# Turned results on all 128 partitions, written by pairs of 64-column products

## Chip, cores, metric

One Trainium2 chip, one core. The metric is the device time of one execution in microseconds (us); lower is better.

## The reference, cut to what matters

The input x is (1, 16, 2048, 2048) float32. It is normalised in 8 groups of channels, goes through a layer that knows only row, column and diagonal structure, and is added back:

```
out = x + sum over 15 basis terms(gn(x), weights[15, 16, 16]) + sum(bias)
```

Two of the 15 terms are full size: one mixes the channels of x[c, r, s] (weights 8), the other the channels of the transposed map x[c, s, r] (weights 6). The other 13 need only the diagonal, the row sums, the column sums and totals, and are spread along rows, along columns, over the whole map or on the diagonal. So each output element needs x[:, r, s], x[:, s, r], a value of its row, one of its column, and on the diagonal one more.

## The kernel before

**Statistics.** For each channel, 16 tiles of 128 rows x 2048 (1 MB) are loaded by SP (L277) into `tiles`, which is the second half of `turned`; VectorE (L588 to L601), ScalarE (L404 to L412) and TensorE (L493) gather means, squares, the diagonal and column sums. TensorE's L493 is four 32-column products per tile, each in its own 32 columns of the array.

**Set-up.** Small tables: `mix` (128x128, both full-size terms with the norm's scale and the identity), `spread`/`along` (values along columns, three bf16 parts), `per_row`, `on_diag`. SP issues the strips of block 0 and the first four units of rows (L305 to L309), then waits for the tables and for `along_ready` 4 (L310, L311) before it issues the strips of block 1 (L312).

**Blocks.** The map is cut in 8x8 blocks of 256x256. 28 pair blocks (r, s) with r different from s give both out[r, s] and out[s, r]; then 8 diagonal blocks follow. A block is 8 units of 8 rows per quarter; a unit is 2048 elements per partition. Partition = channel*4 + quarter (64 partitions) for one side.

- *Direct* rows x[:, r, s] are loaded by SP (`load_rows`, L265, four 128 KB transfers a unit) into partitions 0 to 63 of `mixed_in` (LOWER). It has four unit slots; the transfer for unit k+4 is issued once TensorE has mixed unit k (L321).
- *Strips* x[c, s, r] are loaded by ScalarE's queue (`load_strips`, L269, sixteen 256 KB transfers a block, each 32 partitions) into partitions 64 to 127 of `turned` (UPPER), two buffers by the block's parity. They are issued between the evictions: channels 0 to 8 of block p+2 at k = 5, 6, 7 of block p, the other seven at k = 0, 1, 2 of block p+1 (`STRIPS_NEXT`, `STRIPS_LATE`).
- VectorE transposes 32x32 pieces of a unit's strips into partitions 64 to 127 of `mixed_in` (`turn`, L637), four units ahead.
- TensorE mixes a unit: four 128x128 products of 512 columns (L545, float32, two passes each), then four bf16 products that add the values along columns (L551). PSUM banks 0 to 3 and 4 to 7 alternate by unit.
- ScalarE evicts: eight ACTIVATEs of 128x256 with the value of the row as bias (L460). Partitions 64 to 127 of `result` now hold out[r, s], 0 to 63 hold the turned out[s, r].
- GpSimd's queue (POOL) stores partitions 64 to 127 of a unit (`store_unit`, L344, four 128 KB transfers).
- VectorE transposes partitions 0 to 63 of `result` back into strips in partitions 0 to 63 of `turned` (`turn_back`, L736); GpSimd stores them during the next block (`store_channels`, L348, sixteen 256 KB transfers a block).
- In diagonal blocks the turned half of the result is computed and evicted but neither turned back nor stored; VectorE adds the diagonal values (L721, L729).

Orders written by hand: VectorE alternates `turn_back(k)` and `turn(k+4)` (`finish_block`); POOL, at the start of a block, waits until the block before is wholly turned back (L361), and then alternates two strips and one unit.

Of the kernel before, what the change touches and what calls it, by code (L numbers as in the profile page):

```python
# [33 lines left out]
Q = 4  # L34
# [15 lines left out]
FREE = 2  # L50
# [3 lines left out]
PIECE_DMAS = Q * 16  # L54
SLOTS_IN = 4
ALL_DIRECT = BLOCKS * (UNITS // SLOTS_IN) * PIECE_DMAS
STRIP_DMAS = C * 16

# [48 lines left out]
def program(nc, x, weights, bias, consts, out):  # L107
    with ExitStack() as ctx:
# [7 lines left out]
        turned = sb("turned", [P, 2, SB * C8 * B])  # L116
# [7 lines left out]
        per_row = sb("per_row", [P, N // Q])  # L124
        on_diag = sb("on_diag", [P, N // Q])
        along_now = sb("along_now", [VP, 2, B], BF16)
        per_row_now = sb("per_row_now", [P, 2, M_BLOCK])
# [4 lines left out]
        tiles = turned[:, 1, :].rearrange("p (k n) -> p k n", k=RING1)  # L132
# [18 lines left out]
        vec = turned[0:VP, 1, 0:N]  # L151
        full = turned[0:VP, 1, N:2 * N]
        middle = turned[0:VP, 1, 2 * N:2 * N + N // 2].bitcast(BF16)
# [13 lines left out]
        row_mix = table(VP, Q * P).rearrange("p (q n) -> p q n", q=Q)  # L167
# [3 lines left out]
        const_diag_mix = table(VP, H)  # L171
# [28 lines left out]
        turned_ready, mixed, evacuated, taken = sem("turned_ready"), sem("mixed"), sem("evacuated"), sem("taken")  # L200
# [18 lines left out]
        def direct_dram(t, at_block, kk, rr):  # L219
            r, s = at_block  # L220
            return t[:, bass.ds(r * B + (rr * M_BLOCK + kk * 2 * M_UNIT), 2 * M_UNIT), bass.ds(s * B, B)]

        def piece_side(t, base, kk, rr):
            slot = kk % 2
            return t[base + rr:base + H:Q, slot * PIECE:(slot + 1) * PIECE].rearrange("p (m s) -> p m s", s=B)

        def channel_dram(t, at_block, c):
            r, s = at_block
            return t[c, bass.ds(s * B, B), bass.ds(r * B, B)].rearrange("(b s) r -> s b r", s=32)

        def channel_side(base, par, c):
            lo = base + 32 * (c // C8)
            return turned[lo:lo + 32, par, :].rearrange("p (b c r) -> p b c r", b=SB, c=C8)[:, :, c % C8, :]

        def unit_strips(base, par, k):

            v = turned[base:base + H, par, :].rearrange("p (b c r) -> p b c r", b=SB, c=C8)
            return v.rearrange("p b c (q m) -> p m b c q", q=Q)[:, k * M_UNIT:(k + 1) * M_UNIT]

        def unit_side(t, base, k):  # L240

            lo = unit_cols(k)
            return t[base:base + H, lo:lo + UNIT].rearrange("p (m b s) -> p m b s", b=SB, s=32)
# [16 lines left out]
        def unit_slot(t, base, k, rr):  # L260
            lo = unit_cols(k)
            return t[base + rr:base + H:Q, lo:lo + UNIT].rearrange("p (m s) -> p m s", s=B)

        def load_rows(eng, at_block, k, rr):
            eng.dma_start(unit_slot(mixed_flat, LOWER, k, rr), unit_rows(x, at_block, k, rr)).then_inc(direct_loaded[k % SLOTS_IN], 16)  # L265

        def load_strips(eng, at_block, par, cs):
            for c in cs:
                eng.dma_start(channel_side(UPPER, par, c), channel_dram(x, at_block, c)).then_inc(turned_loaded[par], 16)  # L269
# [5 lines left out]
        def _(sp):  # L275
# [31 lines left out]
            for k in range(SLOTS_IN):  # L307
                for rr in range(Q):
                    load_rows(sp, first, k, rr)  # L309
# [4 lines left out]
            def block_rows(p, diag=False, next_diag=False, last=False):  # L314
                here = place(sp, p, diag)
                following = None if last else place(sp, p + 1, next_diag)
                unit_mixed = [p * UNITS + (k + 1) for k in range(UNITS)]
                if not isinstance(p, int):
                    unit_mixed = [sp.snap(sp.to_reg(n)) for n in unit_mixed]
                for k in range(UNITS - SLOTS_IN if last else UNITS):  # L320
                    sp.wait_ge(mixed, unit_mixed[k])  # L321
                    for rr in range(Q):
                        if k + SLOTS_IN < UNITS:
                            load_rows(sp, here, k + SLOTS_IN, rr)
                        else:
                            load_rows(sp, following, k + SLOTS_IN - UNITS, rr)

            with sp.Fori(0, PAIR_BLOCKS // 2 - 1) as i:
                block_rows(i * 2)
                block_rows(i * 2 + 1)  # L330
            block_rows(PAIR_BLOCKS - 2)
            block_rows(PAIR_BLOCKS - 1, next_diag=True)
            with sp.Fori(PAIR_BLOCKS // 2, BLOCKS // 2 - 1) as i:
                block_rows(i * 2, True, True)
                block_rows(i * 2 + 1, True, True)
            block_rows(BLOCKS - 2, True, True)
            block_rows(BLOCKS - 1, True, last=True)
# [3 lines left out]
        def _(pool):  # L341
            def store_unit(at_block, k):
                for rr in range(Q):
                    pool.dma_start(unit_rows(out, at_block, k, rr), unit_slot(result, UPPER, k, rr)).then_inc(direct_stored[k % SLOTS_IN], 16)  # L344

            def store_channels(at_block, par, cs):
                for c in cs:
                    pool.dma_start(channel_dram(out, at_block, c), channel_side(LOWER, par, c)).then_inc(turned_stored[par], 16)  # L348

            def diagonal_block_stores(p):  # L350
                here = place(pool, p, True)
                for k in range(UNITS):
                    pool.wait_ge(taken, p * UNITS + (k + 1 + FREE))
# [436 lines left out]
```

## Time and profile before

| | us |
|---|---|
| median of 3 runs (2725.29 to 2729.96) | 2727.19 |
| the profiled execution | 2733.36 |
| its span | 2731.7 |
| VectorE busy in the span | 2397.0 |
| TensorE busy | 1912.7 |
| ScalarE busy | 1292.6 |
| GpSimd queue busy | 871.9 |

The page gives busy time by engine, by slice of the span and by group of instructions. The statistics take the first 650 us or so, the pair blocks end near 2378 us, the diagonal blocks near 2720 us. "DMA share" is the mean busy share of the 16 DMA engines; since packets overlap a little it can go over 1. q0 is the queue of the stores (GpSimd), q1 that of SP (statistics tiles, direct rows, first strips), q10 that of ScalarE (strips). One packet of a load is 1 KB, one of a store 4 KB.

### The profile page before, as it was taken

The numbers are of one execution on the slowest core, as the hardware profiler recorded it, in microseconds if no ns is written. First come the engines' busy times: TensorE is split into PE (matmuls) and PEld (weight loads), VectorE is DVE, ScalarE is ACT, GpSimd is POOL, SyncE is SP. The second block draws the span as 40 slices with busy tenths as digits, with TensorE's granted clock in tenths as the row PEclk, the third lists the DMA queues.
The fourth block names the chain that finished last, engine by engine and source line by source line (L and its number), as shares of the span: only waits on it lengthen the run. The fifth ranks groups of instructions, "written<-read, shape, count | busy, mean of one in ns | idle before, by whom it ended". The sixth has DMA issues, their size and how long they took to land.

```text
span 2731.7 us, 30119 instructions
## 1 busy us (share of the span) xinstructions
PE 1912.7 (70%) x5594; PEld 649.4 (24%) x5594; DVE 2397.0 (88%) x2102; ACT 1292.6 (47%) x2840; POOL 871.9 (32%) x1604
## 2 busy tenths in 40 slices
PE   5666666666576766767666776676767677768777
PEld 0000000001232222222222222222222223223333
DVE  7777777775799999999999999999999999958675
ACT  4666566664243444443444434344444444446455
POOL 0000000000143444444344444444444434534344
PEclk7666666667799899898999889999998998989999
DMA  9999999999699999999999999999999999999996
GB/s 403 421 421 422 421 421 422 422 421 259 135 294 264 294 287 277 304 283 280 275 284 301 255 307 253 310 282 285 289 286 270 286 291 281 277 267 316 257 299 194
DMA packets 451883, 840.86 MB, mean 308 GB/s; under 512 B 58382, under 2 KB 353294, under 8 KB 418958
## 3 DMA queue, kind: packets, MB, share of 16 engines
q1 hardware_dynamic: 211600, 428.21, 46.8%
q0 software_dynamic: 91136, 268.54, 32.0%
q10 hardware_dynamic: 148990, 142.68, 20.8%
q14 instruction: 139, 1.14, 0.1%
q8 instruction: 18, 0.29, 0.0%
HBM read 570.75 MB, written 268.44 MB: 307 GB/s over the span
## 4 chain that ended last, share of the span: by engine, by line
DVE 36%; issue 22%; DMA 22%; ACT 8%; PE 8%; SPq 2%; ACTq 1%; POOL 0%; DVEq 0%; POOLq 0%
DVE turned L736 23%; DMA turned<-in_x 17%; DVE mixed_in L637 12%; ACT mixed_in L409 7%; PE psum L545 6%; DMA mixed_in<-in_x 4%; PE psum L551 1%; SPq L265 1%; SPq L269 1%; DMA out<-result 1%; ACT result L460 1%; ACT mixed_in L404 1%; ACTq L394 0%; ACTq L269 0%; POOL out L348 0%
## 5 line engine op out<-in xcount | busy, mean ns | idle before, releaser
L545 PE MATMUL psum<-mixed_in,mix 128*128 128x512 f32 x2304 | 1222.5, 680 | 561.2 <-DVE mixed_in L637 443.0
L460 ACT ACTIVATE result<-psum,per_row_now 128x256 f32<-128x256 f32 x2304 | 868.0, 490 | 1009.1 <-PE psum L551 554.8
L637 DVE STREAM_TRANSPOSE mixed_in<-turned 64x2048 f32<-64x2048 f32 x288 | 1055.5, 3665 | 53.2 <-DMA turned<-in_x 29.0
L344 POOL DMA_DIRECT2D out<-result x1152 | 610.7, 531 | 1402.6 <-ACT result L460 1085.5
L736 DVE STREAM_TRANSPOSE turned<-result 64x2048 f32<-64x2048 f32 x224 | 827.4, 3694 | 24.5 <-ACT result L460 17.6
L545 PEld LDWEIGHTS psum<-mixed_in,mix 128*128 128x128 f32 x2304 | 477.3, 216 | 1197.3 <-issue 628.3
L493 PE MATMUL psum<-turned,result 128*32 128x512 f32 x2048 | 421.7, 912 | 220.6 <-DMA turned<-in_x 220.6
L348 POOL DMA_DIRECT2D out<-turned x448 | 261.2, 583 | 449.0 <-DVE turned L736 380.7
L592 DVE BATCH_NORM_STATS2 result<-turned 128x6 f32<-128x512 f32 x640 | 394.7, 679 | 0.0
L551 PE MATMUL psum<-along_now,spread 96*128 96x512 bf16 x1152 | 297.0, 379 | 6.9 <-ACT along_now L437 6.9
L404 ACT ACTIVATE mixed_in<-turned 128x2048 bf16<-128x2048 f32 x96 | 183.3, 1910 | 230.5 <-DMA turned<-in_x 230.5
L588 DVE SCALAR_TENSOR_TENSOR result<-turned,result 128x128 f32<-128x128 f32 x256 | 71.9, 281 | 156.5 <-DMA turned<-in_x 156.2
L409 ACT ACTIVATE mixed_in<-turned,result 128x2048 bf16<-128x2048 f32 x96 | 191.1, 1992 | 1.0
L493 PEld LDWEIGHTS psum<-turned,result 128*32 128x32 f32 x2048 | 48.1, 129 | 594.0 <-DMA turned<-in_x 592.1
L551 PEld LDWEIGHTS psum<-along_now,spread 96*128 96x128 bf16 x1152 | 112.0, 97 | 245.2 <-issue 168.5
L436 ACT COPY per_row_now<-per_row 128x64 f32 (+1 forms) x36 | 8.8, 245 | 148.8 <-issue 75.2
L721 DVE TENSOR_TENSOR diag_add<-on_diag,mask 64x32 f32<-64x32 f32 x64 | 10.2, 159 | 55.4 <-ACT result L460 55.2
L598 DVE BATCH_NORM_AGGREGATE result<-result 128x2 f32<-128x24 f32 x160 | 23.8, 215 | 0.0
L588 DVE DVE_READ_ACCUMULATOR result<-turned,result 128x1 f32 x256 | 21.1, 82 | 0.0
L404 ACT ACTIVATION_READ_ACCUMULATOR mixed_in<-turned 128x1 f32 x96 | 17.9, 187 | 0.0
L409 ACT ACTIVATION_READ_ACCUMULATOR mixed_in<-turned,result 128x1 f32 x96 | 17.9, 186 | 0.0
L729 DVE TENSOR_TENSOR result<-result,diag_add 64x32 f32<-64x32 f32 x64 | 13.4, 210 | 2.2
(94 smaller groups left out, 113.8 us busy)
## 6 DMA issues: line engine op xcount, KB each, us to landing
turned<-in_x SPq DMA_DIRECT2D x256, 1024.0 KB, 14.3
mixed_in<-in_x SPq DMA_DIRECT2D x1152, 128.0 KB, 9.6
out<-result POOLq DMA_DIRECT2D x1152, 128.0 KB, 8.4
turned<-in_x ACTq DMA_DIRECT2D x544, 256.0 KB, 10.8
out<-turned POOLq DMA_DIRECT2D x448, 256.0 KB, 9.6
turned<-in_x SPq DMA_DIRECT2D x32, 256.0 KB, 12.0
result<-in_weights ACTq DMA_DIRECT2D x31, 1.0 KB, 5.8
result<-in_consts SPq DMA_DIRECT2D x1, 290.5 KB, 5.2
```

The source lines that it names most:

```text
L344: pool.dma_start(unit_rows(out, at_block, k, rr), unit_slot(result, UPPER, k, rr)).then_inc(direct_stored[k % SLOTS_IN], 16)
L348: pool.dma_start(channel_dram(out, at_block, c), channel_side(LOWER, par, c)).then_inc(turned_stored[par], 16)
L404: nc.scalar.activation(act_junk[:, n, :], tiles[:, k, :], ACT.Identity, accum_out=act_sums[:, 0, n:n + 1]).then_inc(sums_made, 1)
L409: nc.scalar.activation(act_junk[:, N_ACT + n, :], tiles[:, k, :], ACT.Square, bias=act_means[:, n:n + 1], scale=-1.0, accum_out=act_sums[: ...
L460: one = nc.scalar.activation(result[:, lo:lo + B], banks[:, m, :], ACT.Identity, bias=per_row_now[:, par, k * M_UNIT + m:k * M_UNIT + m + 1])
L493: one = nc.tensor.matmul(psum[32 * j:32 * j + 32, 4, :], const["pick"][:, c:c + 32], tiles[:, g % RING1, j * BANK:(j + 1) * BANK], start=F ...
L545: nc.tensor.matmul(banks[j], mix[:, :], mixed_flat[:, lo:lo + BANK], start=True, stop=False, skip_group_check=True)
L551: one = nc.tensor.matmul(banks[j], spread[0:VP, :], along_now[:, par, :].unsqueeze(1).to_broadcast([VP, units_m, B]), start=False, stop=Tr ...
L588: one = v.scalar_tensor_tensor(dve_junk[:, k, :], tiles[:, k, g * P:(g + 1) * P], 1.0, const["eye"], ALU.mult, ALU.mult, accum_out=ring_di ...
L592: one = v.bn_stats(chunk_stats[:, k, j, :], tiles[:, k, j * BANK:(j + 1) * BANK])
L637: v.transpose(unit_side(mixed_flat, UPPER, k), unit_strips(UPPER, par, k)).then_inc(turned_ready, 1)
L736: return v.transpose(unit_strips(LOWER, par, k), unit_side(result, LOWER, k))
```

## The change

- The strips that come in have a buffer of their own, `strips_in` (128 partitions, one buffer). Even blocks use partitions 64 to 127 for strips and 0 to 63 for direct rows, odd blocks the other way round (`direct_half`, `turned_half`).
- The strips that go out have `strips_out` on all 128 partitions (half the columns of s on each side), two buffers. The statistics' `tiles` now lie in `strips_out`.
- One 128-column product is replaced by 64-column products in pairs, the one to PSUM partitions 0 to 63, the other to 64 to 127. `mix_turned` (every unit): the turned result of one unit, 128 of the 256 columns of s on each side, banks 0 to 3, two banks a unit. `mix_direct` (after every second unit): the direct results of two units, one on each side, banks 4 to 7, one buffer.
- ScalarE evicts a turned unit as eight 128x128, and two direct units together as eight 128x256.
- VectorE's `turn_back` reads 128 partitions x 1024 instead of 64 x 2048. `turn` is as before, on the half that the parity gives.
- `store_channels` issues two transfers of 128 KB for each channel instead of one of 256 KB.
- SP issues the direct rows two units at a time, after every `mixed_d`. It no longer waits for `tables_summed` and `along_ready` before the strips of block 1.
- In diagonal blocks only `mix_direct` and its eviction are left. The diagonal add works on the half that holds the unit.
- The tables of row values are made in two orders (`per_row_t`, `per_row_d`) and copied per block by two small ScalarE copies instead of one.

```diff
-            sp.wait_ge(tables_summed, 1)
-            sp.wait_ge(along_ready, 4)
             load_strips(sp, block_of(1, False), 1, range(C))
...
-                for k in range(UNITS - SLOTS_IN if last else UNITS):
-                    sp.wait_ge(mixed, unit_mixed[k])
...
+                for j in range(PIECES - 2 if last else PIECES):
+                    sp.wait_ge(mixed_d, piece_mixed[j])
+                    for k in (2 * j + SLOTS_IN, 2 * j + 1 + SLOTS_IN):
+                        if k < UNITS:
+                            load_rows(sp, here, par, k)
                         else:
-                            load_rows(sp, following, k + SLOTS_IN - UNITS, rr)
+                            load_rows(sp, following, 1 - par, k - UNITS)
...
+        def direct_half(par):
+            return UPPER if par else LOWER
+
+        def turned_half(par):
+            return LOWER if par else UPPER
...
                 for c in cs:
-                    pool.dma_start(channel_dram(out, at_block, c), channel_side(LOWER, par, c)).then_inc(turned_stored[par], 16)
+                    for side in range(2):
+                        pool.dma_start(strip_rows(out, at_block, c, side * P, P), strip_out(par, c, side)).then_inc(turned_stored[par], 16)
...
+            def evict_turned(p, par, k):
+                act.wait_ge(mixed_t, p * UNITS + (k + 1))
+                wait_if(act, taken, p * UNITS + (k + 1 - SLOTS_IN))
+                to = t_slot(k).rearrange("p (m s) -> p m s", s=P)
+                for m in range(M_UNIT):
+                    one = nc.scalar.activation(to[:, m, :], t_banks(k)[:, m, :], ACT.Identity,
+                                               bias=row_t_now[:, par, k * M_UNIT + m:k * M_UNIT + m + 1])
+                one.then_inc(evicted_t[k % 2], 1)
...
+            def mix_turned(p, par, k):
+                weights_now = mix[:, H:P] if par else mix[:, 0:H]
+                rows = mixed_flat[:, unit_cols(k):unit_cols(k) + UNIT].rearrange("p (m s) -> p m s", s=B)
+                pe.wait_ge(evicted_t[k % 2], p * PIECES + (k // 2 + 1))
+                tiles_now = [(2 * (k % 2) + t, t, side) for t in range(2) for side in range(2)]
+                for bank, t, side in tiles_now:
+                    nc.tensor.matmul(psum[side * H:(side + 1) * H, bank, :], weights_now,
+                                     rows[:, 4 * t:4 * t + 4, side * P:(side + 1) * P],
+                                     start=True, stop=False, skip_group_check=True)
...
+            def mix_direct(p, par, j):
+                weights_now = mix[:, 0:H] if par else mix[:, H:P]
+                pe.wait_ge(evicted_d, p * PIECES + (j + 1))
+                tiles_now = [(4 + t, t, side) for t in range(4) for side in range(2)]
...
+            def mix_block(p, par, diag):
                 for k in range(UNITS):
...
+                    if not diag:
+                        mix_turned(p, par, k)
+                    if k % 2 == 1:
+                        mix_direct(p, par, k // 2)
...
             def turn_back(p, par, k, stored):
 
-                dve.wait_ge(evacuated, p * UNITS + (k + 1 + FREE))
+                dve.wait_ge(evicted_t[k % 2], p * PIECES + (k // 2 + 2))
                 if k == 0:
                     wait_if(dve, turned_stored[par], stored)
-                return v.transpose(unit_strips(LOWER, par, k), unit_side(result, LOWER, k))
+                return v.transpose(unit_strips(strips_out[:, par, :], k), t_slot(k).rearrange("p (m b s) -> p m b s", m=M_UNIT, s=32))
```

## Rows read from the trace of the kernel before

**Rows 1.** The page: span, and busy time of each engine.
```profile
span 2731.7 us, 30119 instructions
...
PE 1912.7 (70%) x5594; PEld 649.4 (24%) x5594; DVE 2397.0 (88%) x2102; ACT 1292.6 (47%) x2840; POOL 871.9 (32%) x1604
```
**Rows 2.** Windows: stretch, length, engines, PEclk, DMA share, GB/s; pair, then diagonal blocks.
```profile
1200.00:2000.00 800.00, 561.30 (x1296) 222.18 (x1296) 793.28 (x216) 331.66 (x893) 355.05 (x649) 0.91 1.01 284
...
2378.00:2720.00 342.00, 279.48 (x732) 119.06 (x732) 238.59 (x187) 187.55 (x502) 139.84 (x263) 0.94 0.98 273
```
**Rows 3.** The page, costliest groups of instructions.
```profile
L545 PE MATMUL psum<-mixed_in,mix 128*128 128x512 f32 x2304 | 1222.5, 680 | 561.2 <-DVE mixed_in L637 443.0
L460 ACT ACTIVATE result<-psum,per_row_now 128x256 f32<-128x256 f32 x2304 | 868.0, 490 | 1009.1 <-PE psum L551 554.8
L637 DVE STREAM_TRANSPOSE mixed_in<-turned 64x2048 f32<-64x2048 f32 x288 | 1055.5, 3665 | 53.2 <-DMA turned<-in_x 29.0
L344 POOL DMA_DIRECT2D out<-result x1152 | 610.7, 531 | 1402.6 <-ACT result L460 1085.5
L736 DVE STREAM_TRANSPOSE turned<-result 64x2048 f32<-64x2048 f32 x224 | 827.4, 3694 | 24.5 <-ACT result L460 17.6
...
L493 PE MATMUL psum<-turned,result 128*32 128x512 f32 x2048 | 421.7, 912 | 220.6 <-DMA turned<-in_x 220.6
L348 POOL DMA_DIRECT2D out<-turned x448 | 261.2, 583 | 449.0 <-DVE turned L736 380.7
...
L436 ACT COPY per_row_now<-per_row 128x64 f32 (+1 forms) x36 | 8.8, 245 | 148.8 <-issue 75.2
```
**Rows 4.** Waits in 1200 to 2000 us: total us, times, longest.
```profile
POOL out L348 <- DVE turned L736: 178.1, 13, 14.1
...
ACT result L460 <- issue: 187.0, 22, 10.9
...
PE psum L545 <- DMA mixed_in<-in_x: 5.8, 1, 5.8
```
**Rows 5.** Timeline near 1562 us: start, length, engine, instructions.
```profile
1562.40 3.02 ACT L460 ACTIVATE result<-psum,per_row_now 128x256 f32<-128x256 f32 x8 [3.61 <-DMA out<-result]
...
1566.15 2.50 POOL L344 DMA_DIRECT2D out<-result  x4 [2.79 <-ACT result L460]
```
**Rows 6.** Windows again (columns as Rows 2), chosen by what the transfers are.
```profile
650.00:668.00 18.00, 10.89 (x56) 6.12 (x48) 3.86 (x15) 9.20 (x13) 0.00 (x0) 0.73 1.14 194
669.00:673.00 4.00, 2.89 (x4) 1.17 (x5) 1.97 (x12) 3.61 (x9) 0.00 (x0) 0.64 1.09 202
680.00:700.00 20.00, 13.13 (x32) 5.28 (x31) 19.35 (x24) 3.16 (x10) 0.00 (x0) 0.76 0.00 0
1574.00:1581.00 7.00, 4.16 (x9) 1.60 (x8) 6.94 (x3) 0.00 (x0) 2.46 (x5) 0.79 1.05 386
1584.00:1590.00 6.00, 4.66 (x13) 1.83 (x12) 5.94 (x3) 3.13 (x10) 4.35 (x8) 1.00 1.13 207
1599.00:1600.00 1.00, 1.00 (x5) 0.29 (x3) 1.00 (x1) 0.00 (x0) 0.00 (x0) 1.00 1.14 351
```
**Rows 7.** DMA queues in 1574 to 1581 us: packets, MB, share of 16 engines.
```profile
q0 software_dynamic: 619, 1.83, 68.7%
```
**Rows 8.** DMA queues in 1599 to 1600 us.
```profile
q10 hardware_dynamic: 193, 0.19, 60.0%
q1 hardware_dynamic: 162, 0.15, 48.7%
```
**Rows 9.** The chain of waits in 2450 to 2520 us (diagonal blocks).
```profile
2512.32 3.44 PE psum L545 x8
2515.75 0.88 PE psum L551 x4
...
2519.30 23.18 DMA mixed_in<-in_x
```
**Rows 10.** SP's queue: its wait before the strips of block 1.
```profile
SPq L311 <- DVE along L694: 29.8, 1, 29.8
```
**Rows 11.** VectorE's timeline in the first pair block, near 747 us.
```profile
747.12 3.77 DVE L736 STREAM_TRANSPOSE turned<-result 64x2048 f32<-64x2048 f32 x1 [17.12 <-ACT result L460]
```

More of the change, by code:

```diff
@@ L307, in _, with block_rows @@
             for k in range(SLOTS_IN):
-                for rr in range(Q):
-                    load_rows(sp, first, k, rr)
-            sp.wait_ge(tables_summed, 1)
-            sp.wait_ge(along_ready, 4)
+                load_rows(sp, first, 0, k)
             load_strips(sp, block_of(1, False), 1, range(C))
-            def block_rows(p, diag=False, next_diag=False, last=False):
+            def block_rows(p, par, diag=False, next_diag=False, last=False):
                 here = place(sp, p, diag)
@@ L527, in _ @@
             for rr in range(Q):
-                nc.tensor.matmul(psum[:, 4, :], row_mix[:, rr, :], vec_m[:, rr, :], start=(rr == 0), stop=(rr == Q - 1))
-            for rr in range(Q):
-                nc.tensor.matmul(psum[UPPER:P, 5, :], diag_mix[:, rr, :], vec_m[:, rr, :], start=(rr == 0), stop=(rr == Q - 1))
+                nc.tensor.matmul(psum[:, 4, :], row_mix_t[:, rr, :], vec_m[:, rr, :], start=(rr == 0), stop=(rr == Q - 1))
+            for side in range(2):
+                half = slice(side * H, (side + 1) * H)
+                for rr in range(Q):
+                    nc.tensor.matmul(psum[half, 5, 0:N // Q // 2], row_mix_d[:, rr, :], vec_side[:, rr, side], start=(rr == 0), stop=(rr == Q - 1))
+                for rr in range(Q):
+                    nc.tensor.matmul(psum[half, 7, 0:N // Q // 2], diag_mix[:, rr, :], vec_side[:, rr, side], start=(rr == 0), stop=(rr == Q - 1))
             pe.wait_ge(means_ready, 1)
@@ L533, in _ @@
             nc.tensor.matmul(psum[:, 6, 0:1], ones_row, bias_col, start=False, stop=True)
-            nc.tensor.matmul(psum[UPPER:P, 7, 0:1], const_diag_mix, col(20, VP), start=True, stop=True).then_inc(tables_summed, 1)
-            def mix_block(p, par):
+            nc.tensor.matmul(psum[:, 7, BANK // 2:BANK // 2 + 1], const_diag_mix, col(20, VP), start=True, stop=True).then_inc(tables_summed, 1)
+            def mix_turned(p, par, k):
[7 more added lines that the diff above has]
+                                     start=True, stop=False, skip_group_check=True)
+                if k == 0:
+                    pe.wait_ge(bias_ready, p * 3 + 3)
+                for bank, t, side in tiles_now:
+                    one = nc.tensor.matmul(psum[side * H:(side + 1) * H, bank, :], spread[0:VP, 0:H],
+                                           along_now[:, par, side * P:(side + 1) * P].unsqueeze(1).to_broadcast([VP, 4, P]),
+                                           start=False, stop=True, skip_group_check=True)
+                one.then_inc(mixed_t, 1)
@@ L554, in mix_block @@
-                    one.then_inc(mixed, 1)
-            with pe.Fori(0, BLOCKS // 2) as i:
-                mix_block(i * 2, 0)
-                mix_block(i * 2 + 1, 1)
+                    if not diag:
+                        mix_turned(p, par, k)
+                    if k % 2 == 1:
+                        mix_direct(p, par, k // 2)
+            with pe.Fori(0, PAIR_BLOCKS // 2) as i:
+                mix_block(i * 2, 0, False)
+                mix_block(i * 2 + 1, 1, False)
+            with pe.Fori(PAIR_BLOCKS // 2, BLOCKS // 2) as i:
+                mix_block(i * 2, 0, True)
+                mix_block(i * 2 + 1, 1, True)
@@ L612, in _ @@
             for rr in range(Q):
-                v.tensor_copy(row_mix[:, rr, UPPER + rr:P:Q], slot_of["A"])
-                v.tensor_copy(row_mix[:, rr, rr:H:Q], slot_of["B"])
+                v.tensor_copy(row_mix_d[:, rr, rr:H:Q], slot_of["A"])
+                for half in range(2):
+                    v.tensor_copy(row_mix_t[:, rr, half * H + rr:(half + 1) * H:Q], slot_of["B"])
                 v.tensor_copy(diag_mix[:, rr, rr:H:Q], slot_of["D"])
@@ L635, in turn @@
                 if k % 2 == 0 and piece_freed:
-                    dve.wait_ge(mixed, p * UNITS + k - 2)
-                v.transpose(unit_side(mixed_flat, UPPER, k), unit_strips(UPPER, par, k)).then_inc(turned_ready, 1)
+                    dve.wait_ge(mixed_d, p * PIECES + (k // 2 - 1))
+                half = turned_half(par)
+                v.transpose(unit_side(half, k), unit_strips(strips_in[half:half + H, :], k)).then_inc(turned_ready, 1)
             dve.wait_ge(sums_kept, ROUNDS)
```

232 lines of the change are left out of this document (124 added, 108 removed).

## The prediction

> **What bounds the kernel now.** I read the busy shares first, then windows by stage, the groups, the waits, and last the transfer rates, because the first view points at one engine and the last qualifies it. Over the span VectorE is the busiest engine, 2397.0 us of 2731.7 [rows 1]. By stage it is sharper: in 1200 to 2000 us, all pair blocks, VectorE is busy 793.28 of 800 us with 216 transposes, so it never waits; a transpose comes every 3.70 us and a block (16) takes 59.3 us. In the diagonal blocks it is busy 238.59 of 342 us and does not bound; a block takes 342 / 8 = 42.8 us [rows 2]. The transposes are the two groups of 3665 and 3694 ns [rows 3]. TensorE waits for transfers only 5.8 us in those 800 us [rows 4]. So far the pair blocks are VectorE's. But the DMA share is 1.01 there as well, at 284 GB/s, and 0.98 in the diagonal blocks at 273 GB/s [rows 2], where the chain of waits goes through TensorE and a single 23.18 us wait for direct rows [rows 9]. The DMA engines are therefore second in the pair blocks and first in the diagonal ones. What a faster VectorE is worth depends on how far they can follow.
>
> **VectorE.** 224 turns back go from 64x2048 to 128x1024. No row has 128 partitions. If the time goes by elements per partition, 3694 ns becomes about 1850; if by elements in all, it stays 3694. The two rows of 64 partitions can't tell; the nearest rows for the question are the page's other VectorE and ScalarE groups, where 128 partitions run at full width (eight 128x256 evictions in 3.02 us [rows 5]), so I take 1850. VectorE's block is then 8 x 3.70 + 8 x 1.87 = 44.6 us, 14.7 less than now: 412 us over 28 blocks is the most that the change can give there.
>
> **TensorE.** Per two units there are 16 float32 products of 64 columns instead of 8 of 128, and twice the bf16 ones. Run alone one after another they would double: a unit takes 3.44 + 0.88 = 4.3 us unhindered at full clock [rows 9], so 8.6 us, or 69 us a block. Run side by side they cost what they do now, 4.3 us a unit and 35 to 38 us a block at the granted 0.91. The statistics show four 32-column products side by side: 2048 took 421.7 us of busy time with a mean of 912 ns each, so over four overlap; the 128-column ones have 2304 in 1222.5 us with a mean of 680 [rows 3]. I take side by side.
>
> **ScalarE.** Eight 128x256 take 3.02 us [rows 5], 0.38 us each. A 128x128 lies between 0.24 (the 128x64 copy) [rows 3] and 0.38; I take 0.30. A block: 64 x 0.30 + 32 x 0.38 = 31.4 us, now 24.2. Its idle time behind its own DMA issues is 187.0 us in these 13.5 blocks [rows 4], 13.9 a block. Together 45.3 us, as much as VectorE, and behind a stalled issue now sit the evictions that free PSUM and feed the turn back. In diagonal blocks ScalarE goes from 24.2 to 12.1 us; nothing waits on it there, so it gives nothing.
>
> **GpSimd's queue.** Four issues take 2.50 us [rows 5]. A unit has 4 + 4 issues instead of 4 + 2, so 5.0 us and 40 us a block. It stays under 44.6 and costs nothing if its waits shrink: today it waits 13.7 us per block for the last turn back [rows 4], and that comes sooner.
>
> **The transfers.** Bytes don't change: a pair block moves 8.39 MB in and 8.39 MB out, a diagonal block 8.39 in and 4.19 out. What changes is where loads land. The strips alone, into partitions 64 to 127, ran at 194 GB/s, the direct rows alone, into 0 to 63, at 202 [rows 6] (the 4.19 MB of strips at 194 end near 669 us). With stores among them the total reaches 386 [rows 6], of which the stores are 1.83 of 7 us x 386 = 2.70 MB [rows 7]. In one microsecond with almost no stores, 0.19 MB of strips and 0.15 MB of direct rows, so different halves, gave 351 GB/s [rows 6, 8]. A microsecond is short, but 351 is far above 202: one half of the partitions takes about 200 GB/s, the two together more. After the change both kinds of load aim at the same half: the strips of block p+2 and, from the third piece of block p on, the direct rows of block p+1 have the parity that puts both in UPPER (p even) or both in LOWER (p odd), and both switch at k = 5. So load-only stretches are held near 203 GB/s (between 202 and 207 in the rows).
>
> The Trainium skill ("SBUF — State Buffer", on the DMA port swizzle) says that partitions 0 to 63 and 64 to 127 each reach eight of the sixteen ports and that 64 partitions were measured at 196 GB/s; the traces' 194 and 202 agree. The same page, on two DMAs for both halves, says that such a pair gains only 6%; the 351 above speaks against it. By that rule sharing a half would cost 6% of the 31.5 us of load-only time in a diagonal block, 1.9 us, 15 in all, where I count 38 below, and the sum would be 23 us lower.
>
> A pair block: stores and loads mixed at 386, stores 261 of it: 8.39 / 0.261 = 32.1 us, in which 4.0 MB of loads pass; the other 4.4 MB at 203 take 21.6 us. Sum 53.7. That takes the best mixed rate. Today's mean one is lower: a block moves 284 x 59.3 = 16.8 MB, of it 2.8 MB in the 13.7 us in which the stores wait [rows 4] at 207 [rows 6], so 14.0 MB in the other 45.6 us, 307 GB/s. With that the sum is 40.3 + 21.6 = 61.9. I take 57, between the two: today's 59.3 are reached with some room, since VectorE never waits. With both halves open to loads it would be 32.1 + 12.5 = 44.6. A diagonal block the same way: 16.1 + 6.4 / 0.203 = 47.5 at the best rate, 51.7 at 307, against 42.8 today; loads alone need 8.39 / 0.203 = 41.3. TensorE, which the chain shows at work between the waits, needs half its time there and gives a little back, so I take the lower, 47.5.
>
> **Direct rows in pairs.** They are issued after two units, so the first of them is needed one piece later, about 14 us, not three units (22 us) later. Today's worst landing in the diagonal blocks is 23.18 us [rows 9]. It fits at 57 us a block, and would be late at 45.
>
> **Start and end.** SP waits 29.8 us before the strips of block 1 [rows 10] while the DMA engines are idle, 680 to 700 us at 0 GB/s [rows 6]. VectorE then waits 17.12 us [rows 11] for a unit whose rows were queued behind those strips. The wait is gone: 4.19 MB pass in the idle stretch, -17 us. The extra table products and copies of the set-up lie beside three transposes and are costed at 0; without that cover, 4 us. At the end a piece is two units: +3 us.
>
> **Sum** against the profiled execution (2733.4, span 2731.7): 28 x (57 - 59.3) = -64; 8 x (47.5 - 42.8) = +38; -17 + 3. Total -40: 2693. The median is 6.2 lower, so 2687. About 0.2% is what can be told from no change here.
>
> **Rivals.**
> - *The transfers follow* (no loss from the shared half, more requests in flight, mixed rates near 386). For: the 386 stretch, and stores that now come from both halves. Against: the diagonal blocks, not held by VectorE, get no more than 273 GB/s [rows 2]. Pair 48, diagonal 40: -316 - 22 - 14 = about 2375. Chance 0.18; something between it and the forecast (pair 52 to 55, 2540 to 2640) another 0.16.
> - *Loads in one half decide* (slower). Place: the turnover at k = 5 to 2 of the next block, where strips and direct rows queue for one half. Pair 61.9, diagonal 51.7, the upper ends above: +73 + 71 - 14 = +130, 2857. With such a diagonal block it decides from a pair block of 57.3 us on. For: 203 GB/s against 8.39 MB in 42.8 us = 196 GB/s needed just to hold today's diagonal block. Against: stores fill other engines meanwhile. Chance 0.30.
> - *The turn back costs the same on 128 partitions*: VectorE stays at 59.3, the shared half costs the diagonal 38, start and end -14: 2751. Chance 0.03.
> - *The pairs don't run side by side*: TensorE 69 us a block at full clock, 76 at 0.91: +450, 3180. Against: the statistics' rows. Chance 0.03.
>
> **How the numbers follow.** The forecast (small gain, 2640 to 2720) has 0.30. Range: 2500 to 2830; below lies the core of the first rival, above it the worst of the second and the double TensorE. Faster 0.61, same 0.07, slower 0.32.
>
> **What would show it.** Right: VectorE in the pair blocks at 75 to 80% busy with turns back of 1.85 us, idle behind transfers or evictions; TensorE or VectorE waiting on mixed_in or strips loads; stretches of q1 and q10 together with few stores near 200 GB/s and never at 350; diagonal blocks above 43 us with TensorE under 60% busy; pairs of 64-column products overlapping; no 17 us hole at the start. Wrong: load-only stretches above 250 GB/s, VectorE still above 95%, or diagonal blocks under 42 us.

## The result, and the profile after

The changed kernel takes 3017.35 us, the median of 4 runs (3001.93 to 3029.86), against 2728.57 us for the kernel before on the same chip. The ratio is 1.1057 [1.0996, 1.1118]: slower by 10.6%, outside the range. The page of the profiled execution, its span and busy times, answers to [rows 1]:

```profile
span 3028.2 us, 37463 instructions
...
PE 1878.2 (62%) x8306; PEld 572.2 (19%) x8306; DVE 1987.7 (66%) x2109; ACT 1343.6 (44%) x3516; POOL 1111.9 (37%) x2052
```

VectorE did what was hoped, 1987.7 us busy where it was 2397.0, and the time went up by more than it gave. To see in which stage, I divide every run by the turns back: from the first to the last are 28 pair blocks, and what is left of the span behind the last is 8 diagonal blocks with the end. Their line in the view of one source line (shortest, median, longest ns; first and last start):

```profile
L807 DVE STREAM_TRANSPOSE strips_out<-result x224: 1831/1922/2031, 698.1 to 2520.2; 128x1024 f32<-128x1024 f32 x112
```

A pair block is (2520.2 - 698.1) / 28 = 65.1 us, a diagonal one (3028.2 - 2520.2) / 8 = 63.5. Before they were 59.7 and 45.1 by the same division (it puts some 2 us more on a diagonal block than the prediction's windows did). So 28 x 5.4 = 151 us were lost in pair blocks and 8 x 18.4 = 147 in diagonal ones. Windows (columns as Rows 2): the pair and the diagonal blocks of [rows 2], then three short stretches of a pair block.

```profile
1200.00:2000.00 800.00, 535.02 (x2336) 195.12 (x2332) 539.03 (x197) 364.21 (x1212) 425.01 (x780) 0.80 0.99 255
2600.00:2980.00 380.00, 152.82 (x592) 47.81 (x590) 186.68 (x141) 76.07 (x207) 98.47 (x185) 0.71 0.94 190
...
1524.00:1528.00 4.00, 4.00 (x28) 1.83 (x26) 2.49 (x1) 2.36 (x7) 0.00 (x0) 1.00 0.12 31
1528.00:1536.00 8.00, 6.08 (x36) 2.22 (x32) 8.00 (x4) 6.69 (x24) 4.89 (x9) 1.00 1.07 179
1540.00:1550.00 10.00, 4.57 (x14) 1.41 (x16) 5.12 (x2) 2.17 (x8) 7.63 (x15) 0.67 1.05 338
```

No compute engine is near full now. The DMA engines' share hardly fell (0.99 in pair blocks, 0.94 in diagonal ones), but they carry less: 255 GB/s where it was 284, in diagonal blocks 190 where it was 273. The three short stretches show how: at 1524 the DMA engines have next to nothing to do (31 GB/s), then comes a stretch of loads at 179, and only with stores among them 338. In the second of them nothing is stored, and both kinds of load go to the same half (q10 carries the strips, q1 the direct rows):

```profile
DMA packets 1506, 1.44 MB, mean 179 GB/s; under 512 B 105, under 2 KB 1506, under 8 KB 1506
## 3 DMA queue, kind: packets, MB, share of 16 engines
q10 hardware_dynamic: 1029, 1.00, 72.8%
q1 hardware_dynamic: 477, 0.43, 34.6%
```

The costliest groups, as [rows 3], give the cost of an operation and what the engine waited for:

```profile
L706 DVE STREAM_TRANSPOSE mixed_in<-strips_in 64x2048 f32<-64x2048 f32 x288 | 1055.8, 3666 | 298.2 <-PE psum L605 294.7
...
L583 PE MATMUL psum<-mixed_in,mix 128*64 128x512 f32 x1792 | 620.8, 827 | 591.5 <-DMA mixed_in<-in_x 567.0
...
L600 PE MATMUL psum<-mixed_in,mix 128*64 128x512 f32 x2304 | 594.5, 661 | 297.2 <-DMA mixed_in<-in_x 261.1
...
L807 DVE STREAM_TRANSPOSE strips_out<-result 128x1024 f32<-128x1024 f32 x224 | 430.2, 1920 | 295.6 <-DMA out<-strips_out 265.7
```

TensorE waits 567.0 + 261.1 us for `mixed_in<-in_x`, the direct rows. In the waits of 1200 to 2000 us that is 244.6 us where it was 5.8 [rows 4]:

```profile
PE psum L583 <- DMA mixed_in<-in_x: 244.6, 56, 8.2
POOL out L363 <- ACT result L480: 229.1, 34, 13.5
DVE mixed_in L706 <- PE psum L605: 129.5, 28, 12.6
DVE strips_out L807 <- DMA out<-strips_out: 125.6, 12, 16.0
```

The chain of waits in the diagonal blocks, 2600 to 2760 us (start, length, what), repeats itself every 29 to 33 us:

```profile
2632.74 5.63 PE psum L600 x16
2638.38 0.88 PE psum L605 x8
...
2639.83 0.59 SPq L287
2640.68 0.57 SPq L287
...
2644.85 0.56 SPq L287
2645.67 19.70 DMA mixed_in<-in_x
2665.37 0.32 issue
2665.70 6.22 PE psum L600 x16
```

TensorE mixes a piece (two units) and signals; SP issues eight transfers, 0.8 us apart; 19.70 us behind the last issue they have landed; TensorE goes on. Each turn of the chain holds a second piece, about 10 us behind the first, which is not on the chain: in TensorE's timeline L600 starts at 2632.74 and again at 2642.50 us, then stands still for 16.98 us. Two pieces in up to 33 us make a block of 4 pieces up to 66 us. All four unit slots run empty, and are filled, within some 10 us of each other. Before, what TensorE waited for was the rows of one unit [rows 9].

### The profile page after: what moved, and what is told of

Its sections match the earlier page's. It is cut to its first block, busy times and chain, and to the rows that moved or that the text cites. A ratio compares the mean times of both kernels' runs of the same rounds, so it can differ in the third digit from the quotient of the medians.

```text
span 3028.2 us, 37463 instructions
## 1 busy us (share of the span) xinstructions
PE 1878.2 (62%) x8306; PEld 572.2 (19%) x8306; DVE 1987.7 (66%) x2109; ACT 1343.6 (44%) x3516; POOL 1111.9 (37%) x2052
## 4 chain that ended last, share of the span: by engine, by line
DMA 51%; PE 21%; SPq 13%; ACT 7%; issue 5%; DVE 1%; ACTq 1%; POOL 0%; POOLq 0%; DVEq 0%
DMA mixed_in<-in_x 40%; SPq L287 13%; DMA strips_out<-in_x 12%; PE psum L600 10%; PE psum L583 7%; ACT mixed_in L430 6%; PE psum L605 2%; PE psum L589 1%; DVE mixed_in L706 1%; ACT mixed_in L425 0%; ACTq L415 0%; ACT result L480 0%; ACTq L411 0%; ACT result L427 0%; PE psum L551 0%
## 5 line engine op out<-in xcount | busy, mean ns | idle before, releaser
L706 DVE STREAM_TRANSPOSE mixed_in<-strips_in 64x2048 f32<-64x2048 f32 x288 | 1055.8, 3666 | 298.2 <-PE psum L605 294.7
L583 PE MATMUL psum<-mixed_in,mix 128*64 128x512 f32 x1792 | 620.8, 827 | 591.5 <-DMA mixed_in<-in_x 567.0
L469 ACT ACTIVATE result<-psum,row_t_now 128x128 f32<-128x128 f32 x1792 | 488.8, 410 | 773.8 <-PE psum L589 759.4
L600 PE MATMUL psum<-mixed_in,mix 128*64 128x512 f32 x2304 | 594.5, 661 | 297.2 <-DMA mixed_in<-in_x 261.1
L480 ACT ACTIVATE result<-psum,row_d_now 128x256 f32<-128x256 f32 x1152 | 436.3, 490 | 539.9 <-PE psum L605 533.4
L807 DVE STREAM_TRANSPOSE strips_out<-result 128x1024 f32<-128x1024 f32 x224 | 430.2, 1920 | 295.6 <-DMA out<-strips_out 265.7
L368 POOL DMA_DIRECT2D out<-strips_out x896 | 496.9, 555 | 169.9 <-issue 90.4
L529 PE MATMUL psum<-strips_out,result 128*32 128x512 f32 x2048 | 420.1, 909 | 221.5 <-DMA strips_out<-in_x 221.5
L659 DVE BATCH_NORM_STATS2 result<-strips_out 128x6 f32<-128x512 f32 x640 | 394.7, 680 | 0.0
L583 PEld LDWEIGHTS psum<-mixed_in,mix 128*64 128x64 f32 x1792 | 159.0, 174 | 870.7 <-issue 779.6
L600 PEld LDWEIGHTS psum<-mixed_in,mix 128*64 128x64 f32 x2304 | 202.4, 157 | 626.4 <-issue 556.7
L589 PE MATMUL psum<-along_now,spread 96*64 96x512 bf16 x896 | 174.9, 467 | 6.5 <-ACT along_now L459 6.5
L605 PE MATMUL psum<-along_now,spread 96*64 96x512 bf16 x1152 | 150.8, 379 | 0.0
```

The lines of the kernel that those rows point to most:

```text
L368: pool.dma_start(strip_rows(out, at_block, c, side * P, P), strip_out(par, c, side)).then_inc(turned_stored[par], 16)
L469: one = nc.scalar.activation(to[:, m, :], t_banks(k)[:, m, :], ACT.Identity, bias=row_t_now[:, par, k * M_UNIT + m:k * M_UNIT + m + 1])
L480: one = nc.scalar.activation(result[:, lo:lo + B], banks[:, m, :], ACT.Identity, bias=row_d_now[:, par, j * M_UNIT + m:j * M_UNIT + m + 1])
L529: one = nc.tensor.matmul(psum[32 * j:32 * j + 32, 4, :], const["pick"][:, c:c + 32], tiles[:, g % RING1, j * BANK:(j + 1) * BANK], start=F ...
L583: nc.tensor.matmul(psum[side * H:(side + 1) * H, bank, :], weights_now, rows[:, 4 * t:4 * t + 4, side * P:(side + 1) * P], start=True, sto ...
L600: nc.tensor.matmul(psum[side * H:(side + 1) * H, bank, :], weights_now, mixed_flat[:, lo:lo + BANK], start=True, stop=False, skip_group_ch ...
```

## Experiments

**Theories.** A: loads that share a half of the partitions are slow, and this alone makes the loss. B: rows released two units at a time (with the direct products that wait for both) make it. C: both, and a third cause in diagonal blocks, where the direct results have one PSUM buffer, banks 4 to 7, while before two sets alternated. The kernels below take the causes off the changed kernel or put them into the one before. "Pair" and "diagonal" are us a block by the division above.

| kernel | median us | ratio to before, same chip | pair | diagonal |
|---|---|---|---|---|
| before | 2728.57 | 1 | 59.7 | 45.1 |
| b_same | 2838.17 | 1.0404 [1.0372, 1.0435] | 61.1 | 52.9 |
| b_coarse | 2798.59 | 1.0252 [1.0226, 1.0279] | 59.8 | 53.1 |
| b_both | 2929.11 | 1.0724 [1.0687, 1.0761] | 63.1 | 58.5 |
| after | 3017.35 | 1.1057 [1.0996, 1.1118] | 65.1 | 63.5 |
| a_opp | 2815.37 | 1.0307 [1.0271, 1.0343] | 60.0 | 55.3 |
| a_unit | 2793.87 | 1.0243 [1.0214, 1.0272] | 58.4 | 55.6 |
| a_opp_unit | 2719.12 | 0.9956 [0.9938, 0.9975] | 56.8 | 53.7 |
| a_opp_psum | 2688.20 | 0.9792 [0.9763, 0.9822] | 57.4 | 46.2 |
| a_split | 2550.24 | 0.9292 [0.9267, 0.9316] | 52.4 | 46.7 |
| a_chan | 3079.29 | 1.1263 [1.1224, 1.1303] | 67.2 | 63.0 |
| a_wait | 3071.33 | 1.1158 [1.1106, 1.1209] | 66.0 | 64.8 |

**The halves by themselves.** A kernel of transfers alone, in stages: SP's queue loads the rows as the kernel does, ScalarE's the strips, either into opposite halves or into the same, without and with stores. The stores read the half that the loads of their kind do not write.

> Transfers alone: eight stages with all three queues at rest between them, no computation, the output is left mostly unwritten. Stages: strips into partitions 64-127 alone; rows into 0-63 alone; strips 0-63 with rows 64-127; both into 64-127; strips 64-127 with rows 0-63 and 8.4 MB of stores; both into 64-127 with the same stores; opposite again; both into 0-63. Theory of the half (loads into one half of the partitions share about 200 GB/s): alone 195 to 205, opposite halves 330 to 400, same half 195 to 205; with stores the opposite stage takes about 16.8 MB / 380 = 44 us, the same-half stage about 54 us. Theory of the queue (a queue of 1 KB packets can't go over 200 GB/s, halves don't matter): alone 200, but same half like opposite, 350 or more, and both stages with stores alike.

The queues of two stages without stores, first opposite halves (270 to 280 us), then both in one half (96 to 114 us):

```profile
DMA packets 3639, 3.41 MB, mean 341 GB/s; under 512 B 310, under 2 KB 3639, under 8 KB 3639
...
q1 hardware_dynamic: 1867, 1.70, 56.5%
q10 hardware_dynamic: 1772, 1.71, 54.4%
```

```profile
DMA packets 3961, 3.72 MB, mean 207 GB/s; under 512 B 330, under 2 KB 3961, under 8 KB 3961
...
q10 hardware_dynamic: 1981, 1.91, 58.7%
q1 hardware_dynamic: 1980, 1.81, 55.3%
```

341 against 207 GB/s, though each DMA engine is as busy in one as in the other: the microsecond of 351 in [rows 6] was no accident. In 306 to 322 us, both in partitions 0 to 63, it was 208, so neither half is special. One queue alone was not quite at the 195 to 205 expected: strips 219 (2 to 18 us), rows 179 (42 to 56 us). With stores among the loads the gap is smaller, 322 (146 to 176 us) against 285 GB/s (206 to 236 us). These two stages took 60 and 68 us, where 44 and 54 were expected: the order and the difference came, the rates were lower.

**Each cause alone in the kernel before.** b_same lets the strips come into partitions 0 to 63, where the direct rows go (the strips that go out change over to 64 to 127, from where the units are stored too); b_coarse lets SP issue rows for two units at a time; b_both does both.

```diff
-                eng.dma_start(channel_side(UPPER, par, c), channel_dram(x, at_block, c)).then_inc(turned_loaded[par], 16)
+                eng.dma_start(channel_side(LOWER, par, c), channel_dram(x, at_block, c)).then_inc(turned_loaded[par], 16)
...
-                for k in range(UNITS - SLOTS_IN if last else UNITS):
+                for k in range(1, UNITS - SLOTS_IN if last else UNITS, 2):
...
```

> The kernel before, with one thing of the change: incoming strips lie in partitions 0-63, like the direct rows (outgoing strips in 64-127); everything else is as it was. Theory of the half: the diagonal blocks go from 42.8 us to 48 to 52, the pair blocks from 59.3 to 60 to 62, in all 2790 to 2880. Theory of late rows alone (what slows the changed kernel is that direct rows are issued two units at a time): no difference, 2727 within 10.

> The kernel before, with another thing of the change: SP issues the direct rows of two units after every second unit instead of one after each; halves as before. Theory of late rows: TensorE waits for direct rows, diagonal blocks go from 42.8 us to 50 or more, pair blocks stay near 59.3 to 60 since three units of slack become two; in all 2780 to 2850. Theory of the half alone: no difference, 2727 within 10.

> Both of these edits together in the kernel before. If the two explain the changed kernel's diagonal blocks (66 us against 42.8), this one shows 60 us or more there, and pair blocks of 61 to 66; in all 2900 to 3000. If the two only add, 55 us and 2850.

All three times lie in what was expected if both causes are real; b_both's diagonal block, 58.5 us, stays under the 60 that would have explained the changed kernel's. With the PSUM buffers and VectorE's work left as they were, the shared half costs 110 us (0.0404 x 2728.6, as with all differences of ratios below) and the coarse release 69, both together 198. That is a little over their sum of 179: a slower landing makes a burst worse. Where the loss lies matters: b_coarse leaves the pair blocks as they were (59.8; VectorE, at 787.38 of 800 us, still sets them), and costs 8.0 us in every diagonal block. In the diagonal blocks, which store no strips, b_same's loss (7.8 us each, 63 in all) is that of the loads; in the pair blocks (1.4 us each) its edit also moved the stores of the strips, and the two are not told apart. The turns across halves in b_same are no dearer (3590 ns, 3665 before). Between b_both and the changed kernel remain 5.0 us a diagonal block and 2.0 a pair block.

**Each cause taken off the changed kernel.** a_opp loads strips and rows into opposite halves, so that the turn writes across. a_unit gives up the pairing of the direct products: after every unit its own four, and its rows are released at once.

```diff
         def direct_half(par):
-            return UPPER if par else LOWER
+            return LOWER if par else UPPER
...
-                weights_now = mix[:, H:P] if par else mix[:, 0:H]
+                weights_now = mix[:, 0:H] if par else mix[:, H:P]
...
-                v.transpose(unit_side(half, k), unit_strips(strips_in[half:half + H, :], k)).then_inc(turned_ready, 1)
+                v.transpose(unit_side(H - direct_half(par), k), unit_strips(strips_in[half:half + H, :], k)).then_inc(turned_ready, 1)
```

```diff
-                for j in range(PIECES - 2 if last else PIECES):
-                    sp.wait_ge(mixed_d, piece_mixed[j])
...
+                for j in range(UNITS - SLOTS_IN if last else UNITS):
+                    sp.wait_ge(mixed_d, unit_mixed[j])
...
-                    if k % 2 == 1:
-                        mix_direct(p, par, k // 2)
+                    mix_direct(p, par, k)
```

> The changed kernel with the halves of the direct rows swapped: rows of even blocks in partitions 64-127, of odd blocks in 0-63, so that the strips of block p+2 and the direct rows of block p+1, in flight together, aim at opposite halves; VectorE turns the strips across into the other half. All else as in the change. Theory of the half: what it cost in the kernel before (about 110 us alone) comes back, 2870 to 2930, with stretches of both load queues over 300 GB/s. If late rows and stores alone slow the change: 3000 to 3030.

> The changed kernel with the direct products made unit by unit (64 columns, not in pairs) and the direct rows released and issued after each unit, as before the change. Halves as in the change. Theory of late rows: the 70 to 90 us that the coarse release cost in the kernel before come back in spite of 4.3 us more TensorE time per two units: 2920 to 2960. If the products' pairing matters more than the release: 3020 or more.

> Both edits. If shared half and late rows explain the whole loss of the change, this one is at 2727 or below (VectorE now 44.6 us a block): 2600 to 2720. If something third is left (in the diagonal blocks 40 us, in the pair blocks 55 us were not explained by the two edits of the kernel before), 2750 to 2850.

Each alone gave back more than expected, 0.0750 and 0.0814 of the time of before, 205 and 222 us; both together gave 300. Read from a_opp_unit upwards, the shared half alone costs 78 us (a_unit), release and products in pairs alone 96 (a_opp), both together 300. So 174 of the 300 come from the two by themselves, and 126 need both: late rows hurt less where they are asked for one by one, and a burst hurts less where it lands fast. A alone and B alone both fall. 2719 us lies at the very end of the 2600 to 2720 that was expected if nothing third is left, so the time alone does not decide on a third cause; the waits do. In a_opp_unit the rows are no longer waited for; its window and two of its waits in 1200 to 2000 us, then the first rows of the waits in its diagonal blocks (2330 to 2680 us):

```profile
1200.00:2000.00 800.00, 726.00 (x2707) 281.89 (x2706) 635.15 (x226) 415.70 (x1392) 490.89 (x904) 0.99 0.98 296
```

```profile
DVE strips_out L808 <- DMA out<-strips_out: 91.8, 14, 8.8
...
PE psum L583 <- DMA mixed_in<-in_x: 3.7, 3, 1.5
```

```profile
ACT result L480 <- PE psum L607: 224.1, 26, 11.0
POOL out L363 <- DVE result L801: 215.2, 53, 16.4
DVE diag_add L793 <- ACT result L480: 133.1, 28, 16.4
...
PE psum L602 <- ACT result L480: 105.2, 28, 15.0
```

Two things are left. In pair blocks TensorE is busy 726.00 of 800 us at a granted clock of 0.99, the price of direct products that no longer run in pairs. In diagonal blocks TensorE waits 105.2 us for ScalarE to empty the one buffer.

**A second PSUM buffer in diagonal blocks.** Banks 0 to 3 lie idle there; a_opp_psum is a_opp_unit with every second piece in them.

```diff
+                low = 0 if diag and j % 2 == 0 else 4
                 if side == 0:
-                    pe.wait_ge(evicted_d, p * PIECES + (j + 1))
+                    pe.wait_ge(evicted_d, p * PIECES + (j if diag else j + 1))
...
```

> The kernel with opposite halves and unit-wise direct products (2719 us) with two PSUM buffers for the direct result in the diagonal blocks alone (banks 0 to 3 are idle there). There TensorE waited 52 of 180 us for the eviction. If the single buffer is the third cause: diagonal blocks go from 53 us to 44 to 47, in all 2650 to 2680, pair blocks as they are. If transfers hold them: 2705 to 2725.

The diagonal block falls from 53.7 to 46.2 us, the ratio from 0.9956 to 0.9792. Its median is 2688.20; since it ran on a chip on which the kernel before took 2748.06, the ratios are what to compare. 8 x 7.5 = 60 us were won in diagonal blocks and 28 x 0.6 = 17 lost in pair blocks, which the edit does not touch. The third cause of C is shown. What makes the last 2.0 us of a pair block between b_both and the changed kernel is not shown; a_split below does without them.

**Pairs without coarse release.** a_split pairs the direct products inside a unit, the even rows of the unit to PSUM partitions 0 to 63 and the odd ones to 64 to 127. So a unit's rows are free after the unit, products still run side by side, and with two banks a unit there are two buffers. Loads go to opposite halves. Stores are issued by piece.

```diff
-            def mix_direct(p, par, j):
+            def mix_direct(p, par, k):
...
-                pe.wait_ge(evicted_d, p * PIECES + (j + 1))
-                tiles_now = [(4 + t, t, side) for t in range(4) for side in range(2)]
+                pe.wait_ge(evicted_d[k % 2], p * PIECES + (k // 2 + 1))
+                tiles_now = [(4 + 2 * (k % 2) + t, t, side) for t in range(2) for side in range(2)]
...
-                    nc.tensor.matmul(psum[side * H:(side + 1) * H, bank, :], weights_now, mixed_flat[:, lo:lo + BANK],
+                    nc.tensor.matmul(psum[side * H:(side + 1) * H, bank, :], weights_now, rows[:, 4 * t + side:4 * t + 4:2, :],
```

> The changed kernel with opposite halves (as in a_opp) and the direct products still in pairs, but within one unit: even rows of the unit on partitions 0-63, odd rows on 64-127. So the direct rows are released unit by unit at no TensorE time, and two banks a unit leave two buffers for the direct result. Theory that shared half, late rows and the single direct buffer are the whole loss: pair blocks 50 to 54 us (transfers near 310 to 330 GB/s), diagonal blocks 42 to 46, in all 2500 to 2630. If the transfers at 284 GB/s were the real limit of the pair blocks all along: pair blocks 57 to 59, 2680 to 2740.

2550.24 us, ratio 0.9292: 7.1% faster than the kernel before, the fastest of all. Its window of pair blocks, a row of its waits there, and the first row of its waits in diagonal blocks (2200 to 2480 us):

```profile
1200.00:2000.00 800.00, 602.02 (x2900) 218.71 (x2898) 681.38 (x242) 450.90 (x1499) 527.32 (x971) 0.91 1.04 318
```

```profile
PE psum L589 <- DMA mixed_in<-in_x: 154.5, 65, 7.8
```

```profile
ACT result L486 <- DMA out<-result: 180.1, 23, 15.6
```

The DMA engines now carry 318 GB/s at a share of 1.04, with VectorE at 85%. No compute engine is above that, and what TensorE waits for most is direct rows (154.5 us). By these views the transfers bound here, as the prediction had it, but at 318 GB/s where before had 284; in diagonal blocks it is the stores that are waited for. The edit changes several things at once, so its time shows that the loss is gone, not what each part gave.

**Earlier strip stores.** Theory: VectorE's 265.7 us behind `out<-strips_out` hold the pair blocks, and stores issued earlier in a block, in lots of 6, 6 and 4 channels, take them away.

```diff
-                        store_channels(behind, 1 - par, range(2 * k, 2 * k + 2))
+                        store_channels(behind, 1 - par, {0: range(0, 6), 2: range(6, 12), 4: range(12, 16)}.get(k, ()))
```

> The changed kernel with the turned strips of the block behind stored in three lots (6, 6, 4 channels at k = 0, 2, 4) instead of two channels at each k. VectorE's turn back waits 265.7 us in all, 26 times, for the strips to be stored. Theory that this late store is the third cause: the waits go and the pair blocks win 1 to 2 us each, 2960 to 3000. If these waits only stand in for the late rows: within 10 us of 3017.

The wait is gone, and the kernel is slower still, 1.1263, outside both ranges (2960 to 3000, and within 10 us of 3017). Its groups of waits show where it went:

```profile
L706 DVE STREAM_TRANSPOSE mixed_in<-strips_in 64x2048 f32<-64x2048 f32 x288 | 1056.9, 3670 | 560.2 <-PE psum L605 557.0
...
L583 PE MATMUL psum<-mixed_in,mix 128*64 128x512 f32 x1792 | 627.0, 834 | 642.2 <-DMA mixed_in<-in_x 632.4
...
L807 DVE STREAM_TRANSPOSE strips_out<-result 128x1024 f32<-128x1024 f32 x224 | 428.4, 1912 | 92.7 <-ACT result L469 89.8
```

VectorE waits longer than in the changed kernel, 653 us over both groups against 594, now behind TensorE, and TensorE waits 65 us longer for rows in front of L583 and 26 us less in front of L600 (234.8 us). The wait for stores stood where the engine would otherwise have waited for rows; it was no bound. That lots of stores delay the rows is a likely reason for the extra 2%, argued from these groups and not tried by itself.

**The removed waits of SP.** a_wait puts the two lines back in front of the strips of block 1.

```diff
+            sp.wait_ge(tables_summed, 1)
+            sp.wait_ge(along_ready, 4)
             load_strips(sp, block_of(1, False), 1, range(C))
```

> The changed kernel with SP's two waits before the strips of block 1 put back. Theory of the start (their removal was to bring 17 us): 3025 to 3040. If the first blocks are paced by something else: 3010 to 3022.

1.1158 against 1.1057, 0.0101 x 2728.6 = 28 us, with intervals that just overlap. Both ranges (3025 to 3040, and 3010 to 3022) are missed in us; scaled by the ratio it is 3045. The trace has the hole: of 640 to 800 us, the wait for direct rows, which is at most 7.0 us long in the changed kernel, and SP's own (660 to 740 us).

```profile
PE psum L585 <- DMA mixed_in<-in_x: 43.7, 4, 28.7
```

```profile
SPq L332 <- DVE along L765: 29.3, 1, 29.3
```

The tenth turn back starts at 786.38 us where it is 764.11 in the changed kernel: the hole costs 22 us in the first blocks. By the division above a_wait's pair blocks are 1.0 us longer than the changed kernel's, 27 in all, and most of that is this hole. Its diagonal blocks are 1.3 us longer, 11 in all, which the edit does not touch; that part may be no more than two executions on two chips. So the removal is a gain of about 22 us.

## Why the prediction was wrong, step by step

- *VectorE*: right in the cost of a turn back, 1920 ns where 1850 were taken. But it was busy 67% in pair blocks, not the 75 to 80% of the list of signs.
- *TensorE, side by side*: right. Sixteen instructions of 64 columns, eight pairs, take 3.65 us, about what eight of 128 columns took (3.44 [rows 9]):

```profile
1500.11 3.65 PE L600 MATMUL psum<-mixed_in,mix 128*64 128x512 f32 x16
```

- *ScalarE*: the size is right, eight 128x128 in 2.18 us, 0.27 each for 0.30 taken. Wrong was "nothing waits on it there" for the diagonal blocks. With one PSUM buffer TensorE waits on just these evictions; a_opp_psum puts that at 7.5 us a diagonal block, once the rows come in time. The list of changes ahead of the prediction has the buffer ("banks 4 to 7, one buffer"), and no term of the sum did.

```profile
1500.36 2.18 ACT L469 ACTIVATE result<-psum,row_t_now 128x128 f32<-128x128 f32 x8 [3.83 <-PE psum L589]
```

- *GpSimd's queue*: right, it bounds nothing. It waits for direct evictions (229.1 us in the 800), which come in pairs and late.
- *The transfers*: right in kind, too small in size. The stretch of loads shown ran at 179 GB/s and not near 350, as the list of signs said. The diagonal term was 47.5 for 42.8, +4.7 a block; b_same, which has this cause alone, shows +7.8. In the pair blocks b_same shows only +1.4, since VectorE's 59.3 and not the transfers set the block before; on the changed kernel, where nothing hides it and the coarse release adds to it, a_opp shows 5.1 a block. The 57 us taken there was a mean of two sums of bytes over rates. Such a sum holds only while the DMA engines always have something to do, and the 31 GB/s at 1524 us show that they had not. That is the smaller part, though: their mean share of 0.99, against 1.05 to 1.07 in the full stretches, puts such holes at less than a tenth of the time (an estimate from these shares).
- The sentence of the Trainium skill ("SBUF — State Buffer", on two DMAs for both halves), that such a pair gains 6% over a single one, does not hold here: the pair ran at 341 GB/s, one queue alone at 219, two queues into one half at 207. By it the prediction would have been further off: the 23 us it gives count the diagonal blocks alone, and 6% of the 21.6 us of load-only time in each of 28 pair blocks would be another 36 (an estimate).
- *Direct rows in pairs*: this is the step that failed. It was costed at 0, with the words "It fits at 57 us a block". The prediction's own numbers spoke against it: it gives the first rows about 14 us and stands today's worst landing, 23.18 us, beside it; and in its own diagonal block of 47.5 us a piece is only 11.9. It also left out that eight issues instead of four stand ahead of the last transfer (8 x 0.82 = 6.6 us), and that after two pieces mixed one behind the other nothing is loaded ahead. The chain shows 6.4 + 19.7 us from the end of the products (2639.26) to landing. b_coarse, which has the coarse release alone, shows +8.0 us a diagonal block where the prediction had 0, 69 us in all. a_unit, which takes the pairs off the changed kernel, gives 6.7 us a pair and 7.9 us a diagonal block back although it makes TensorE work longer.
- *Start*: -17 predicted, about -22 in the trace of a_wait. *End*: the +3 was not measured by itself.
- *Rivals*: "loads in one half decide" has the right sign and the right first cause, and its 2857 is close to b_same's 2838; for the 160 us between it and 3017 it had no term: neither the release of rows in pairs nor the one PSUM buffer. "The transfers follow" was wrong, since its first condition, no loss from the shared half, does not hold. a_split, where the halves are opposite, has a pair block of 52.4 us, which lies in the 52 to 55 between that rival and the forecast.

## What to carry to other kernels

Where a change makes one engine hand back buffers in larger lots, compare the time until the first is needed with issue plus landing of the whole lot, as measured, and cost the difference; a sum of bytes over rates doesn't see it. Count the PSUM buffers of every stage, also of the one in which the change only takes work away. If two queues load at once, let them aim at different halves of the partitions, and pair small products within the unit that frees the buffer, not across two.

## What was not expected of the hardware

- Two queues of 1 KB packets carry 341 GB/s into different halves and 207 into one. With stores among them the penalty is smaller (322 and 285 GB/s).
- The mean granted clock of TensorE was 0.71 in diagonal blocks of the changed kernel, where it stands still for rows between the pieces, up to 20.7 us at a time, against 0.94 before [rows 2] and 0.99 in the pair blocks of a_opp_unit, where it is busy 91%. The pieces on the chain of 2600 to 2760 us (16 instructions each) took 5.2 to 6.4 us, where one at full clock took 3.65. So the work behind a late transfer was longer too; this was read from the trace and not tried by itself.
- A 32x32 transposition of 64 partitions onto the other half costs no more than in place (3590 ns in b_same and 3670 in a_opp, 3665 before).
